# A graph network kernel: SyncE fetches one gathered column of every fourth group row by row, and the gathered rows get four buffers instead of two

## The chip, the cores and the metric

The kernel runs on one core of one Trainium2 chip. The metric is the device time of one execution in microseconds (us). The same program was run three times, and once more under the hardware profiler.

## The reference

12,500 nodes with 64 features, 400,000 edges sorted by target node. One message layer, then two layers of graph attention with 4 heads of 16 channels:

```
h = relu(layernorm(x));  msg = relu(h[src] + edge_attr @ Wl + bl)
x = x + (h + segment_sum(msg, dst)) @ Wn + bn
h = relu(layernorm(x))
each attention layer:  h' = h @ W.T
  alpha = leaky_relu(a_src[src] + a_dst[dst] + a_edge)
  softmax of alpha over the edges of one dst, then segment_sum(alpha * h'[src], dst)
  batch norm, relu (layer 2 adds its input first)
```

What matters here is `h[src]` and `h'[src]`: for each of the 400,000 edges, in each of three passes, one row of a node table is read (64 floats = 256 B in the message pass; 72 floats = 288 B in the attention passes: 4 heads of 17 sums and 4 scores).

## The kernel before

The edges are cut into 128 chunks of 3,125, one for each SBUF partition, and a chunk into 125 **groups** of 25 edges. A group is one step of every engine's loop: 128 x 25 edges. A **column** t of a group is the 128 edges that stand at place t of the 128 chunks.

There are three edge stages, each its own block: `message_edges`, and `attention_edges` for layer 0 and 1. Between them stand node stages, which the change leaves as they are. In an edge stage:

- GpSimd (POOL) gathers the table rows of a group with one indirect DMA for each column, 128 rows each (L766, L1392). In the message stage it gathers all G = 25 columns. In the attention stages it gathers FEW = 23, and TensorE picks the other PICKS = 2 from a copy of the table in SBUF by one-hot matmuls (L1411), which VectorE prepares and finishes (`make_hot`, `take_picked`). Rows land in `rows_g[k]`, k = group mod 2: two buffers. Before a group POOL waits for its indices and for the group before the last to be used up: `projected` in the message stage, `used` in the attention stages.
- SyncE (SP) loads the indices of the group four ahead as soon as a group is gathered (`more_idx`, L716, L1356), and the other inputs of the group two ahead as soon as a group is used (`more_attr`, L725; `more_inputs`, L1359 and L1360). Its instructions run in the written order: a wait holds up all that stands behind it.
- Message stage: TensorE multiplies the edge features (L802), waits for the gathered rows and adds them (L808), in two halves; ScalarE applies relu (L841), VectorE scans along the edges (L941), ScalarE writes out (L844, L846). In the first half of the groups VectorE also makes one-hot tiles (L949, L951) and TensorE counts edges with them.
- Attention stages: VectorE waits for the rows at L1513 (scores), ScalarE takes exponentials (L1435, L1436), VectorE multiplies (L1524, which signals `used`) and scans (L1527), then takes the picked rows of the next group (L1487, L1489) and makes its next one-hot tiles (L1480), with which TensorE picks.

The loops are over quads: `QUADS` = 31 turns of AHEAD = 4 groups, and one last group. The waits ahead of a group on POOL, before the change (message stage, attention stage):

```
pool.wait_ge(projected, READY + 2 * (4 * i + q) - 2)     # READY = 4
pool.wait_ge(used[k], 2 * i + q // 2 + 1)                # used starts at 1
```

Of the kernel before, what the change touches and what calls it, by code (L numbers as in the profile page):

```python
# [23 lines left out]
FEW = G - PICKS  # L24
PIECES = 3
# [80 lines left out]
class Memory:  # L106


    def __init__(self, nc, ctx, ins):
# [11 lines left out]

        self.turn = ctx.enter_context(nc.semaphore("turn"))
# [64 lines left out]
        self.idx = sb("idx", [P, AHEAD, G], U32)  # L187
        self.psum = ctx.enter_context(nc.psum_tensor("psum", [P, 4096], F32))
# [31 lines left out]
def run(eng, body):  # L220

    with eng.Fori(0, PAIRS) as i:
        for k in range(2):
            body(k, 2 * i + k, i)
    body(0, 2 * PAIRS, PAIRS)


# [5 lines left out]
def run_quads(eng, body):  # L233

    with eng.Fori(0, QUADS) as i:
        for q in range(AHEAD):
            body(q, 4 * i + q, i)
    body(0, 4 * QUADS, QUADS)


def run_halves(eng, first, between, second, close=None):

    for start, end, body in ((0, HALF, first), (HALF, PAIRS, second)):
        with eng.Fori(start, end) as i:
            for k in range(2):
                body(k, 2 * i + k, i)
            if close is not None:
                close(i)
        if start == 0:
            between()  # L250
    second(0, 2 * PAIRS, PAIRS)
# [377 lines left out]
def message_edges(nc, m, ctx, unordered):  # L629
# [11 lines left out]
    gathered = [sem(f"gathered{k}") for k in range(2)]  # L641
# [28 lines left out]
    rows_g = [m.area(k * G * D, G, D) for k in range(2)]  # L670
    at = 2 * G * D
    zeros = m.area(at, 500)
    pick_src = m.area(at + 500, GROUPS, PICKS, dt=I32)
    pick_place = m.area(at + 500 + GROUPS * PICKS, GROUPS, PICKS)
    at += G * D
# [6 lines left out]
    rows_out = [m.area(at + k * G * D, G, D) for k in range(2)]  # L682
    SPLIT = ((0, 13), (13, G))
# [4 lines left out]
    READY = 4  # L688
# [4 lines left out]
    dst_v = m.dst.rearrange("(p f) -> p f", p=P)  # L693
    out_v = m.edge_sums[0:E].rearrange("(p f) c -> p f c", p=P)
# [16 lines left out]
    with nc.Block() as blk:  # L711

        @blk.sync
        def _(sp):
            def load_idx(q, g):
                sp.dma_start(m.idx[:, q, :], src_v[:, bass.ds(g * G, G)]).then_inc(m.idx_in[q], 16)  # L716

            for q in range(AHEAD):
                load_idx(q, q)
            sp.dma_start(dst_all, dst_v).then_inc(dst_in, 16)  # L720
            sp.dma_start(ew_all, m.edge_w.rearrange("(p f) -> p f", p=P)).then_inc(ew_in, 16)

            def stream(edge_attr):
                def load_attr(k, g):
                    sp.dma_start(attr[k][0:D], edge_attr[:, bass.ds(g * G, G), :]).then_inc(attr_in[k], 16)  # L725

                def more_idx(q, i):
                    sp.wait_ge(gathered[q % 2], 16 * G * (2 * i + q // 2 + 1))
                    sp.sem_inc(m.turn, 1)
                    load_idx(q, 4 * i + q + AHEAD)  # L730

                def more_attr(q, i):
                    sp.wait_ge(projected, READY + 2 * (4 * i + q + 1))
                    sp.sem_inc(m.turn, 1)
                    load_attr(q % 2, 4 * i + q + 2)

                for k in range(2):
                    load_attr(k, k)
                with sp.Fori(0, QUADS - 1) as i:
                    for q in range(AHEAD):  # L740
                        more_idx(q, i)
                        more_attr(q, i)
                more_idx(0, QUADS - 1)
                for q in range(3):
                    more_attr(q, QUADS - 1)

            with sp.If(unordered < 1):
                stream(ins["edge_attr"])
            with sp.If(unordered > 0):
                stream(m.edge_attr)  # L750
            sp.wait_ge(adst_cleared, 48)

        @blk.gpsimd
        def _(pool):
# [5 lines left out]
            def body(q, g, i):  # L760
                k = q % 2
                pool.wait_ge(m.idx_in[q], 16 * (i + 1))
                pool.wait_ge(projected, READY + 2 * (4 * i + q) - 2)
                pool.sem_inc(m.turn, 1)
                for t in range(G):
                    pool.indirect_dma_start(rows_g[k][:, t, :], None, m.relu_table,  # L766
                                            bass.IndirectOffsetOnAxis(m.idx[:, q, t:t + 1], 0)).then_inc(gathered[k], 16)
# [11 lines left out]
            body(0, 4 * QUADS, QUADS)  # L779

        @blk.tensor
        def _(pe):
# [13 lines left out]
            def project(k, g, n):  # L796

                pe.wait_ge(attr_in[k], 16 * (n + 1))
                for half, (lo, hi) in enumerate(SPLIT):
# [4 lines left out]
                    if half == 0:  # L804
                        pe.wait_ge(gathered[k], 16 * G * (n + 1))
                    for t in range(lo, hi, BANK):
                        end = min(t + BANK, hi)
                        last_one = nc.tensor.matmul(proj[:, (t - lo) * D:(end - lo) * D], m.ident[:, :],  # L808
                                                    rows_g[k][:, t:end, :].rearrange("p g c -> p (g c)"),
                                                    start=False, stop=True)  # L810
# [10 lines left out]
            def first(k, g, n):  # L821
                project(k, g, n)
# [11 lines left out]
        def _(act):  # L834
            def body(k, g, n):
# [7 lines left out]
                act.wait_ge(scanned, g + 2)  # L843
                nc.scalar.activation(rows_out[k], sums[k][:, :, 1:W].rearrange("p c g -> p g c"), ACT.Copy).then_inc(rows_ready, 1)  # L844
# [3 lines left out]
            def close(i):  # L848

                for k in range(2):  # L850
                    act.wait_ge(stored[k], 16 * (i + 1))
# [17 lines left out]
            run_halves(act, body, between, body, close)  # L869
            act.wait_ge(stored[0], 16 * (PAIRS + 1))  # L870

        @blk.vector
        def _(dve):
# [10 lines left out]
            dve.sem_inc(relued, 1)  # L884

# [53 lines left out]
            def scan(k, g, n):  # L939
# [14 lines left out]
            def first(k, g, n):  # L954
                for slot in range(2):
                    make_hot(slot, 2 * g + slot, 2 * g + slot + 1)
                scan(k, g, n)

            def between():
                make_hot(0, GROUPS - 1, GROUPS)  # L960
# [227 lines left out]
def message_nodes(nc, m, ctx):  # L1188
# [18 lines left out]
    last_sums = m.area(3 * G * D + D * W, D, W)  # L1207
# [77 lines left out]
def attention_edges(nc, m, ctx, layer):  # L1285
# [10 lines left out]
    gathered = [sem(f"gathered{k}") for k in range(2)]  # L1296
# [26 lines left out]
    rows_g = [take(G, ROW) for _ in range(2)]  # L1323
# [19 lines left out]
    src_v = m.src.bitcast(U32).rearrange("(p f) -> p f", p=P)  # L1343
    w_v = m.edge_w.rearrange("(p f) -> p f", p=P)
# [6 lines left out]
    with nc.Block() as blk:  # L1351

        @blk.sync
        def _(sp):
# [6 lines left out]

            def more_idx(q, i):
                sp.wait_ge(gathered[q % 2], 16 * FEW * (2 * i + q // 2 + 1))
# [3 lines left out]
            def more_inputs(q, i):  # L1367
                sp.wait_ge(used[q % 2], 2 * i + q // 2 + 2)
                sp.sem_inc(m.turn, 1)
                load_inputs(q % 2, 4 * i + q + 2)  # L1370

# [4 lines left out]
            with sp.Fori(0, QUADS - 1) as i:  # L1376
                for q in range(AHEAD):
                    more_idx(q, i)
                    more_inputs(q, i)
            more_idx(0, QUADS - 1)  # L1380
# [4 lines left out]
        def _(pool):  # L1385
            def body(q, g, i):
                k = q % 2
                pool.wait_ge(m.idx_in[q], 16 * (i + 1) + idx_loads(q, layer + 1))
                pool.wait_ge(used[k], 2 * i + q // 2 + 1)
                pool.sem_inc(m.turn, 1)  # L1390
                for t in range(FEW):
                    pool.indirect_dma_start(rows_g[k][:, t, :], None, m.att_table,  # L1392
                                            bass.IndirectOffsetOnAxis(m.idx[:, q, t:t + 1], 0)).then_inc(gathered[k], 16)
# [29 lines left out]
        def _(act):  # L1423
# [8 lines left out]
            def body(k, g, n, more=True):  # L1432
# [4 lines left out]
                if more:  # L1437
                    lay_out(1 - k, g + 1, n + k)
                act.wait_ge(scanned, g + 2)
                nc.scalar.activation(rows_out[k][:, :, ACC:ROW], maxima[k][:, :, 1:W].rearrange("p h g -> p g h"), ACT.Copy)  # L1440
# [7 lines left out]
            with act.Fori(0, PAIRS) as i:  # L1448
                for k in range(2):
                    body(k, 2 * i + k, i)  # L1450

                for k in range(2):
                    act.wait_ge(stored[k], 16 * (i + 1))
            body(0, 2 * PAIRS, PAIRS, more=False)
            act.wait_ge(stored[0], 16 * (PAIRS + 1))

        @blk.vector
        def _(dve):
# [7 lines left out]
            for k in range(2):  # L1466
                dve.sem_inc(used[k], 1)
# [15 lines left out]
            def take_picked(k, g):  # L1483
                for c in range(PICKS):
# [4 lines left out]
                    nc.vector.tensor_reduce(rows_g[k][:, FEW + c, :], chosen.rearrange("p r c -> p c r"), AX.X, ALU.add)  # L1489
                    dve.drain()  # L1490

            def body(q, g, i, ahead=2):
                k, n = q % 2, 2 * i + q // 2
                take_picked(k, g)
# [17 lines left out]
                dve.wait_ge(gathered[k], 16 * FEW * (n + 1))  # L1512
                nc.vector.tensor_tensor(raw, rows_g[k][:, :, ACC:ROW].rearrange("p g h -> p h g"), edge_term, ALU.add)  # L1513
# [10 lines left out]
                nc.vector.tensor_tensor(by_head(terms)[:, :, :, 1:W], by_head(rows_g[k][:, :, 0:ACC].rearrange("p g c -> p c g")),  # L1524
# [309 lines left out]
```

## Time and profile before

| | |
|---|---|
| median of 3 runs | 12103.59 us (12098.70 to 12104.62) |
| profiled execution, its own time | 12106.36 us |
| its span, first to last instruction | 12104.4 us |
| mean granted TensorE clock | 0.747 |
| POOL busy | 8961.9 us, 74% of the span |
| TensorE matmuls / VectorE / ScalarE busy | 7451.0 / 5995.9 / 2618.5 us |
| indirect DMAs of the three edge stages | 3125 + 5750 |

Busy counts only the work of an instruction. For POOL's indirect DMAs the gap between two of them is listed apart as idle time with the releaser "issue": time in which the engine waited for nothing that the profile shows. An engine can so be occupied all the time and show 74%.

### The profile page before, as it was taken

The page shows a single profiled execution, that of the slowest core. Times are in us where ns is not written, and L with a number is a line of the kernel's source. Part 1 is how long each engine was busy: PE and PEld are TensorE (multiplying, and loading weights), DVE is VectorE, ACT ScalarE, POOL GpSimd, SP SyncE. Part 2 cuts the span into 40 slices and gives each one's busy share as a digit, 9 for nine tenths or more (in the row PEclk, how much of TensorE's full clock was granted, in tenths as well). Part 3 has the DMA queues.
Part 4 walks back from the last instruction along what each step waited for, and adds up shares of the span by engine and source line. Part 5 has one row for each costly group of instructions (what it writes and reads, how often), then busy time and mean ns, then how long its engine had stood idle before and what let it go on. Part 6 is the DMA issues. An engine that isn't in the chain of part 4 may idle for free. (4 is left out here: it accounts for less than half of the span.)

```text
span 12104.4 us, 101312 instructions
## 1 busy us (share of the span) xinstructions
PE 7451.0 (62%) x33423; PEld 4115.3 (34%) x33423; DVE 5995.9 (50%) x6201; ACT 2618.5 (22%) x2519; POOL 8961.9 (74%) x9383
## 2 busy tenths in 40 slices
PE   4555555444444467777777777735777777777772
PEld 3444444333333333333333333322333333333331
DVE  5555554111111256656565656534666566666664
ACT  1222221221222122222222222212222222222221
POOL 6777777777777767777777777767777777777775
PEclk7666666555555578888888888857888888888886
DMA  5333333333333122222222222212222222222222
GB/s 135 81 81 78 78 81 77 80 81 77 79 81 78 32 61 63 65 62 66 62 66 62 66 62 66 62 45 48 63 65 63 66 63 66 63 65 63 65 63 65
DMA packets 517923, 830.16 MB, mean 69 GB/s; under 512 B 306825, under 2 KB 311532, under 8 KB 508890
## 3 DMA queue, kind: packets, MB, share of 16 engines
q0 software_dynamic: 299968, 326.02, 15.1%
q10 hardware_dynamic: 75996, 339.90, 7.2%
q1 hardware_dynamic: 141918, 163.77, 6.0%
q8 instruction: 16, 0.26, 0.0%
q14 instruction: 25, 0.20, 0.0%
HBM read 471.99 MB, written 361.81 MB: 69 GB/s over the span
## 5 line engine op out<-in xcount | busy, mean ns | idle before, releaser
L1392 POOL DMA_INDIRECT work<-att_table,idx x5750 | 5461.8, 950 | 1796.1 <-issue 1752.7
L766 POOL DMA_INDIRECT work<-relu_table,idx x3125 | 2963.6, 948 | 961.4 <-issue 952.5
L808 PE MATMUL psum<-work,ident 128*128 128x512 f32 x1000 | 746.3, 902 | 1760.0 <-DMA work<-relu_table,idx 1760.0
L941 DVE TENSOR_TENSOR_SCAN work<-work,psum 128x1664 f32<-128x1664 f32 x125 | 452.6, 3621 | 2642.9 <-ACT psum L841 2642.9
L1411 PE MATMUL psum<-h_nodes,dst_hi 128*128 128x504 bf16 x6000 | 1746.8, 462 | 12.1 <-DVE dst_hi L1480 12.1
L1402 PE MATMUL psum<-ident,chunk_tmp 128*128 128x128 f32 x1000 | 305.5, 461 | 2102.7 <-DVE chunk_tmp L1475 2102.7
L1411 PE MATMUL psum<-h_nodes,dst_lo 128*128 128x504 bf16 x6000 | 1315.9, 376 | 0.0
L802 PE MATMUL psum<-w_edge,stream 65*128 65x64 f32 x6250 | 1054.0, 345 | 172.2 <-ACT psum L841 172.2
L802 PEld LDWEIGHTS psum<-w_edge,stream 65*128 65x128 f32 x6250 | 1015.0, 257 | 332.5 <-ACT psum L841 330.9
L1524 DVE TENSOR_TENSOR psum<-work,psum 128x1700 f32<-128x1700 f32 x250 | 810.2, 3241 | 480.0 <-ACT work L1436 480.0
L1411 PEld LDWEIGHTS psum<-h_nodes,dst_hi 128*128 128x128 bf16 x6000 | 715.4, 119 | 974.8 <-issue 555.3
L1513 DVE TENSOR_TENSOR work<-work 128x100 f32<-128x100 f32 x250 | 83.4, 334 | 1921.1 <-DMA work<-att_table,idx 1920.7
L1411 PE MATMUL psum<-one_hot,dst_lo 128*128 128x504 bf16 x4500 | 997.1, 376 | 0.0
L1411 PE MATMUL psum<-one_hot,dst_hi 128*128 128x504 bf16 x4500 | 997.1, 376 | 0.0
L808 PEld LDWEIGHTS psum<-work,ident 128*128 128x128 f32 x1000 | 295.6, 325 | 2036.8 <-DMA work<-relu_table,idx 1779.9
L1402 PEld LDWEIGHTS psum<-ident,chunk_tmp 128*128 128x128 f32 x1000 | 231.8, 322 | 2223.6 <-DVE chunk_tmp L1475 2223.6
L1527 DVE TENSOR_TENSOR_SCAN work<-work,psum 128x1768 f32<-128x1768 f32 x250 | 959.2, 3837 | 22.8
L1441 ACT ACTIVATE work<-work 128x1700 f32<-128x1700 f32 x250 | 853.4, 3413 | 0.0
L1411 PEld LDWEIGHTS psum<-h_nodes,dst_lo 128*128 128x128 bf16 x6000 | 587.0, 98 | 688.0
L1435 ACT ACTIVATE psum<-work 128x100 f32<-128x100 f32 x250 | 64.4, 258 | 3354.5 <-DVE work L1522 3354.5
L841 ACT ACTIVATE psum<-psum 128x832 f32<-128x832 f32 x250 | 205.4, 822 | 2358.6 <-PE psum L808 2358.6
L1411 PEld LDWEIGHTS psum<-one_hot,dst_hi 128*128 128x128 bf16 x4500 | 440.3, 98 | 516.0
(254 smaller groups left out, 7435.8 us busy)
## 6 DMA issues: line engine op xcount, KB each, us to landing
edge_rows<-work ACTq DMA_DIRECT2D x250, 900.0 KB, 3.7
stream<-in_edge_attr SPq DMA_DIRECT2D x125, 800.0 KB
edge_sums<-work ACTq DMA_DIRECT2D x125, 800.0 KB, 3.3
work<-att_table,idx POOLq DMA_INDIRECT x5750, 2.5
work<-relu_table,idx POOLq DMA_INDIRECT x3125
work<-adst_edges SPq DMA_DIRECT2D x250, 50.0 KB
work<-att_table SPq DMA_DIRECT2D x2, 3528.0 KB, 14.9
adst_edges<-work ACTq DMA_DIRECT2D x1, 6250.0 KB
```

The lines of the kernel that those rows point to most:

```text
L766: pool.indirect_dma_start(rows_g[k][:, t, :], None, m.relu_table, bass.IndirectOffsetOnAxis(m.idx[:, q, t:t + 1], 0)).then_inc(gathered[k] ...
L802: nc.tensor.matmul(proj[:, (t - lo) * D:(t - lo + 1) * D], attr[k][:, t, :], m.w_edge[:, :], start=(t - lo) % BANK == 0, stop=False)
L808: last_one = nc.tensor.matmul(proj[:, (t - lo) * D:(end - lo) * D], m.ident[:, :], rows_g[k][:, t:end, :].rearrange("p g c -> p (g c)"), s ...
L841: nc.scalar.activation(terms[:, :, 1 + lo:1 + hi], proj[:, 0:(hi - lo) * D].rearrange("p (g c) -> p c g", c=D), ACT.Relu).then_inc(relued, 1)
L941: nc.vector.tensor_tensor_scan(sums[k].rearrange("p c g -> p (c g)"), keeps.rearrange("p c g -> p (c g)"), terms.rearrange("p c g -> p (c ...
L1392: pool.indirect_dma_start(rows_g[k][:, t, :], None, m.att_table, bass.IndirectOffsetOnAxis(m.idx[:, q, t:t + 1], 0)).then_inc(gathered[k], 16)
L1402: done = nc.tensor.matmul(ps_lane[:, c, :], lane[:, c, :], m.ident[:, :], start=True, stop=True)
L1411: done = nc.tensor.matmul(ps_rows[c], hots[c][:, b, :], pieces[:, :, piece, :], start=b == 0 and piece == 0, stop=b == RUNS - 1 and piece ...
L1441: nc.scalar.activation(rows_out[k][:, :, 0:ACC], sums[k][:, :, 1:W].rearrange("p c g -> p g c"), ACT.Copy).then_inc(rows_ready, 1)
L1513: nc.vector.tensor_tensor(raw, rows_g[k][:, :, ACC:ROW].rearrange("p g h -> p h g"), edge_term, ALU.add)
L1524: nc.vector.tensor_tensor(by_head(terms)[:, :, :, 1:W], by_head(rows_g[k][:, :, 0:ACC].rearrange("p g c -> p c g")), along(weights[:, :, 1 ...
L1527: nc.vector.tensor_tensor_scan(flat(sums[k]), flat(factors), flat(terms), 0.0, ALU.mult, ALU.add).then_inc(scanned, 1)
```

## The change

In every quad, group 4i (q = 0) gets its last gathered column not from POOL but from SyncE. POOL issues 24 instead of 25 indirect DMAs for such a group in the message stage, 22 instead of 23 in the attention stages; groups q = 1, 2, 3 and the last group are as before. SyncE loads the 128 node numbers of that column into one partition (`row_idx`, one DMA of 128 separate 4-byte elements a quad), reads them into registers in four portions of LOADS = 32, and issues one plain DMA for each row, with an address worked out from the register. The portion q of quad i + 1 is issued after `more_idx` and `more_attr` (or `more_inputs`) of group q of quad i; the four portions of quad 0 stand ahead of the loop. TensorE (message) or VectorE (attention) waits in group 4i for `rows_in` as well.

`rows_g` has four buffers instead of two (in the attention stages three of them lie in the stream area), so POOL waits for the group four back. ScalarE waits for its store of two groups ago right before it writes the output buffer again, no longer at the end of every pair of groups. The counting part of the message stage runs in whole quads: 60 groups take two one-hot tiles each, and the last five tiles (before: one) are made and counted in the pause between the halves.

```diff
+def alone(q):
+    return q == 0
+def tiles_of(q, last, whole):
+    return whole if last or not alone(q) else whole - 1
+def fetch_rows(nc, m, sp, rows, column, table, lo, done):
+    for start in range(lo, lo + ROWS, LOADS):          # ROWS = 32
+        _, nodes = nc.values_load_multi_w_load_instructions(
+            m.row_idx[0:1, start:start + LOADS], engines=[mybir.EngineType.SP], ...)
+        for e, node in enumerate(nodes):
+            sp.dma_start(rows[start + e:start + e + 1, column, :], table[bass.ds(node, 1), :]).then_inc(done, 16)
...
-                with sp.Fori(0, QUADS - 1) as i:
+                for q in range(AHEAD):
+                    more_rows(q, 0)
+                load_row_idx(4)
+                with sp.Fori(0, QUADS - 2) as i:
                     for q in range(AHEAD):
                         more_idx(q, i)
                         more_attr(q, i)
+                        more_rows(q, i + 1)
+                    load_row_idx(4 * i + 8)
...
-                pool.wait_ge(projected, READY + 2 * (4 * i + q) - 2)
+                pool.wait_ge(projected, 2 * (4 * i + q) + 2)          # READY = 8
                 pool.sem_inc(m.turn, 1)
-                for t in range(G):
-                    pool.indirect_dma_start(rows_g[k][:, t, :], ...)
+                for t in range(tiles_of(q, last, G)):
+                    pool.indirect_dma_start(rows_g[q][:, t, :], ...)
...
                     if half == 0:
-                        pe.wait_ge(gathered[k], 16 * G * (n + 1))
+                        pe.wait_ge(gathered[q], 16 * tiles_before(q, i, last, G))
+                        if alone(q) and not last:
+                            pe.wait_ge(rows_in, 16 * P * (i + 1))
...
             def between():
-                count_up(0, GROUPS, close=True)
+                for nth in range(8 * QHALF + 1, GROUPS + 1):
+                    count_up((nth - 1) % 2, nth, close=nth == GROUPS)
...
-                dve.wait_ge(gathered[k], 16 * FEW * (n + 1))
+                dve.wait_ge(gathered[q], 16 * (tiles_before(q, i, last, FEW) + tiles_earlier(q, layer)))
+                if alone(q) and not last:
+                    dve.wait_ge(rows_in, 16 * P * (i + 1))
```

## Rows read from the trace of the kernel before

**Rows 1.** The page: busy time of each engine over the span
```profile
PE 7451.0 (62%) x33423; PEld 4115.3 (34%) x33423; DVE 5995.9 (50%) x6201; ACT 2618.5 (22%) x2519; POOL 8961.9 (74%) x9383
```

**Rows 2.** The page, costliest groups: busy, mean ns | idle before, releaser
```profile
L1392 POOL DMA_INDIRECT work<-att_table,idx x5750 | 5461.8, 950 | 1796.1 <-issue 1752.7
L766 POOL DMA_INDIRECT work<-relu_table,idx x3125 | 2963.6, 948 | 961.4 <-issue 952.5
```

**Rows 3.** Waits of POOL and SP: total us, times, longest
```profile
POOL work L1392 <- DMA idx<-src_ordered: 43.4, 2, 31.8
...
SPq L1364 <- DMA work<-att_table,idx: 4973.9, 242, 28.9
...
SPq L1369 <- DVE psum L1524: 1706.3, 246, 28.2
```

**Rows 4.** Timeline of attention layer 0, gathers around SP's issues: start us, us
```profile
5034.42 1.01 POOL L1392 DMA_INDIRECT work<-att_table,idx  x1 [0.31 <-issue]
5034.54 0.34 SPq L1356 DMA_DIRECT2D idx<-src_ordered  x1
...
5035.74 1.04 POOL L1392 DMA_INDIRECT work<-att_table,idx  x1 [0.30 <-issue]
...
5041.73 0.33 SPq L1359 DMA_DIRECT2D work<-adst_edges  x1
...
5042.09 0.94 POOL L1392 DMA_INDIRECT work<-att_table,idx  x1 [0.30 <-issue]
5042.15 0.38 SPq L1360 DMA_DIRECT2D work<-edge_w_ordered  x1
5043.34 0.95 POOL L1392 DMA_INDIRECT work<-att_table,idx  x1 [0.30 <-issue]
```

**Rows 5.** SP's instructions on L1359: duration ns min/median/max
```profile
L1359 SPq MOVE work<-adst_edges x240: 29/29/29, 4351.3 to 11739.7; - x120
L1359 SPq FUSED_REGOPS  x120: 55/58/65, 4351.2 to 11681.7; - x120
```

**Rows 6.** The one register load on SP, L1795: duration ns min/median/max
```profile
L1795 SPq TENSOR_LOAD <-unordered x1: 472/472/472, 51.4 to 51.4; - x1
```

**Rows 7.** Timelines of ACT and SP at the start: DMAs that touch one partition
```profile
3.46 0.69 ACTq L358 DMA_DIRECT2D w_edge<-in_L_gnn_bl  x1
4.19 0.47 ACTq L358 DMA_DIRECT2D w_node<-in_L_gnn_Wn  x1
...
4.54 0.25 SPq L325 DMA_DIRECT2D x_nodes<-in_x  x1
4.84 0.43 SPq L321 DMA_DIRECT2D x_nodes<-in_x  x1
```

**Rows 8.** DMA to landing of SP's index loads, L1356
```profile
DMA to landing us min/median/max: 1.6/1.7/2.4
```

**Rows 9.** Timeline of attention layer 0, one group's chain
```profile
5034.33 0.33 DVE L1513 TENSOR_TENSOR work<-work 128x100 f32<-128x100 f32 x1 [7.51 <-DMA work<-att_table,idx]
...
5038.22 3.25 DVE L1524 TENSOR_TENSOR psum<-work,psum 128x1700 f32<-128x1700 f32 x1 [1.92 <-ACT work L1436]
...
5051.64 2.02 DVE L1480 TENSOR_TENSOR dst_lo<-psum,run_of 128x1792 bf16<-128x1792 f32 x1
...
5069.89 3.99 PE L1411 MATMUL psum<-one_hot,dst_lo 128*128 128x504 bf16 x18
...
5076.81 0.68 DVE L1487 TENSOR_TENSOR work<-psum,pick_mask 128x504 f32<-128x504 f32 x1 [0.23 <-issue]
...
5080.71 2.02 DVE L1480 TENSOR_TENSOR dst_lo<-psum,run_of 128x1792 bf16<-128x1792 f32 x1
```

**Rows 10.** Timeline of the message stage, from landed rows to `projected`
```profile
2040.64 3.14 PE L808 MATMUL psum<-work,ident 128*128 128x512 f32 x4 [1.15 <-DMA work<-relu_table,idx]
...
2053.01 0.48 SPq L725 DMA_DIRECT2D stream<-in_edge_attr  x1
```

**Rows 11.** Timeline, first gather of attention layer 0
```profile
4311.73 0.96 POOL L1392 DMA_INDIRECT work<-att_table,idx  x1 [31.84 <-DMA idx<-src_ordered]
```

More of the change, by code:

```diff
@@ L24 @@
 FEW = G - PICKS
+ROWS = P // AHEAD
+LOADS = 32
+QHALF = QUADS // 2
 PIECES = 3
@@ L120, in __init__ @@
         self.idx_in = [ctx.enter_context(nc.semaphore(f"idx_in{q}")) for q in range(AHEAD)]
+        self.row_idx_in = ctx.enter_context(nc.semaphore("row_idx_in"))
+        self.gathered = [ctx.enter_context(nc.semaphore(f"gathered{q}")) for q in range(AHEAD)]
         self.turn = ctx.enter_context(nc.semaphore("turn"))
@@ L217, in area @@
         return v
[L220 to L225, printed above, removed]
 def idx_loads(q, passes):
@@ L237, in run_quads, with run_halves, tiles_before, tiles_in @@
             body(q, 4 * i + q, i)
-    body(0, 4 * QUADS, QUADS)
-def run_halves(eng, first, between, second, close=None):
-    for start, end, body in ((0, HALF, first), (HALF, PAIRS, second)):
+    body(0, 4 * QUADS, QUADS, last=True)
+def run_halves(eng, first, between, second):
+    for start, end, body in ((0, QHALF, first), (QHALF, QUADS, second)):
         with eng.Fori(start, end) as i:
[L245 to L248, printed above, removed]
+            for q in range(AHEAD):
+                body(q, 4 * i + q, i)
         if start == 0:
             between()
-    second(0, 2 * PAIRS, PAIRS)
+    second(0, 4 * QUADS, QUADS, last=True)
+def alone(q):
+    return q == 0
+def tiles_of(q, last, whole):
+    return whole if last or not alone(q) else whole - 1
+def tiles_before(q, i, last, whole):
+    return i * tiles_of(q, False, whole) + tiles_of(q, last, whole)
+def tiles_in(q, whole):
+    return QUADS * tiles_of(q, False, whole) + (whole if q == 0 else 0)
+def tiles_earlier(q, layer):
+    return tiles_in(q, G) + layer * tiles_in(q, FEW)
+def fetch_rows(nc, m, sp, rows, column, table, lo, done):
+    for start in range(lo, lo + ROWS, LOADS):
+        _, nodes = nc.values_load_multi_w_load_instructions(
+            m.row_idx[0:1, start:start + LOADS], engines=[mybir.EngineType.SP], min_val=0, max_val=N - 1,
+            skip_runtime_bounds_check_because="they are numbers of nodes")
+        for e, node in enumerate(nodes):
+            sp.dma_start(rows[start + e:start + e + 1, column, :], table[bass.ds(node, 1), :]).then_inc(done, 16)
 def layer_norm(nc, dve, x, y, sq, stat, cols, std_wanted, std_ready, nth):
@@ L640, in message_edges @@
     attr_in = [sem(f"attr_in{k}") for k in range(2)]
-    gathered = [sem(f"gathered{k}") for k in range(2)]
+    gathered = m.gathered
+    rows_in = sem("rows_in")
     projected = sem("projected")
@@ L669, in message_edges @@
     attr = [m.area(k * G * P, G, P, parts=D + 1, of=m.stream) for k in range(2)]
[L670 to L675, printed above, removed]
+    rows_g = [m.area(q * G * D, G, D) for q in range(AHEAD)]
+    at = AHEAD * G * D
     keeps = m.area(at, D, W)
@@ L742, in stream @@
                         more_attr(q, i)
+                        more_rows(q, i + 1)
+                    load_row_idx(4 * i + 8)
+                for q in range(AHEAD):
+                    more_idx(q, QUADS - 2)
+                    more_attr(q, QUADS - 2)
+                    more_rows(q, QUADS - 1)
                 more_idx(0, QUADS - 1)
@@ L778, in _ @@
             between()
-            body(0, 4 * QUADS, QUADS)
+            body(0, 4 * QUADS, QUADS, last=True)
         @blk.tensor
@@ L834, in _, with body @@
         def _(act):
-            def body(k, g, n):
+            def body(q, g, i, last=False):
+                k = q % 2
                 act.wait_ge(scanned, g + 1)
@@ L884, in _ @@
             dve.sem_inc(relued, 1)
+            for k in range(2):
+                dve.sem_inc(stored[k], 16)
             dve.wait_ge(dst_in, 16)
@@ L952, in make_hot, with first @@
                                         along(lanes, 1, G), ALU.is_equal).then_inc(hot, 1)
-            def first(k, g, n):
+            def first(q, g, i):
                 for slot in range(2):
                     make_hot(slot, 2 * g + slot, 2 * g + slot + 1)
-                scan(k, g, n)
+                scan(q, g, i)
             def between():
-                make_hot(0, GROUPS - 1, GROUPS)
+                for nth in range(8 * QHALF + 1, GROUPS + 1):
+                    make_hot((nth - 1) % 2, nth - 1, nth)
                 dve.wait_ge(counts_closed, 1)
@@ L1295, in attention_edges @@
     inputs_in = [sem(f"inputs_in{k}") for k in range(2)]
-    gathered = [sem(f"gathered{k}") for k in range(2)]
+    gathered = m.gathered
+    rows_in = sem("rows_in")
     used = [sem(f"used{k}") for k in range(2)]
@@ L1322, in attention_edges @@
     maxima = [take(H, W) for _ in range(2)]
-    rows_g = [take(G, ROW) for _ in range(2)]
+    rows_g = [take(G, ROW)] + [m.area(q * G * ROW, G, ROW, of=m.stream) for q in range(AHEAD - 1)]
     rows_out = [take(G, ROW) for _ in range(2)]
@@ L1375, in _ @@
                 load_inputs(k, k)
-            with sp.Fori(0, QUADS - 1) as i:
+            load_row_idx(0)
+            for q in range(AHEAD):
+                more_rows(q, 0)
+            load_row_idx(4)
+            with sp.Fori(0, QUADS - 2) as i:
                 for q in range(AHEAD):
@@ L1379, in _ @@
                     more_inputs(q, i)
+                    more_rows(q, i + 1)
+                load_row_idx(4 * i + 8)
+            for q in range(AHEAD):
+                more_idx(q, QUADS - 2)
+                more_inputs(q, QUADS - 2)
+                more_rows(q, QUADS - 1)
             more_idx(0, QUADS - 1)
@@ L1430, in lay_out, with body @@
                 nc.scalar.activation(adst_s[:, :, 1:W], adst_in[k].rearrange("p g h -> p h g"), ACT.Copy).then_inc(laid_out, 1)
-            def body(k, g, n, more=True):
+            def body(q, g, i, last=False):
+                k, n = q % 2, 2 * i + q // 2
                 act.wait_ge(scores_ready, g + 1)
@@ L1436, in body @@
                 nc.scalar.activation(by_head(factors), along(args[:, 0, :, :], 2, HC), ACT.Exp).then_inc(exps_ready, 1)
-                if more:
+                if not last:
                     lay_out(1 - k, g + 1, n + k)
                 act.wait_ge(scanned, g + 2)
+                act.wait_ge(stored[k], 16 * (n + 1))
                 nc.scalar.activation(rows_out[k][:, :, ACC:ROW], maxima[k][:, :, 1:W].rearrange("p h g -> p g h"), ACT.Copy)
@@ L1447, in _ @@
             lay_out(0, 0, 0)
[L1448 to L1455, printed above, removed]
+            run_quads(act, body)
+            act.wait_ge(stored[0], 16 * (PAIRS + 2))
+            act.wait_ge(stored[1], 16 * (PAIRS + 1))
         @blk.vector
```

88 lines of the change are left out of this document (56 added, 32 removed).

## The prediction

> **What bounds the kernel now.** I read the busy line first, then the groups of POOL's gathers, then who waited for whom, then the timeline of single groups. By busy time POOL leads with 74%, TensorE has 62% [rows 1]. That looks loose, but in POOL's two gather groups nearly all idle time is "issue", not a wait [rows 2]: the reader is to add the two. In the attention stages a gather occupies POOL for (5461.8 + 1752.7) / 5750 = 1.2547 us, in the message stage for (2963.6 + 952.5) / 3125 = 1.2532 us. All 8,875 gathers so take 11,131 us of a span of 12,104 us. Outside of that POOL waits for indices in two places, 43.4 us, both at the start of an attention stage, the longest 31.8 us [rows 3]; no wait for a free buffer (`projected`, `used`) shows at all. So in all three edge stages POOL alone sets the pace, 25 x 1.2532 = 31.3 us a group in the message stage and 23 x 1.2547 = 28.9 us in the attention stages. Everything else, SP too, waits for it: SP's queue spends 4,974 us of the attention stages on landed gathers and 1,706 us on VectorE [rows 3].
>
> **What the change removes.** 31 gathers in each edge stage: 31 x 1.2532 + 62 x 1.2547 = 38.8 + 77.8 = 116.6 us, all of it on the path that sets the end. This holds as long as POOL stays the bound.
>
> **The four buffers and the later store wait.** Worth nothing by themselves, since POOL never waits for a buffer now. They are a reserve: POOL can be three groups, some 86 to 94 us, ahead of the engines that use the rows. ScalarE's moved wait for its store is on no path to POOL. The five tiles in the pause between the halves move work within VectorE and TensorE, four tiles more there, about 25 us of late start for one group, covered by the same reserve. Were POOL still two buffers deep, this pause would cost part of those 25 us once.
>
> **What the change adds, on SP.** Each quad, 128 rows, which are four register loads of 32 values and 128 times address arithmetic and an issue. The cost of one row, c, has three parts.
> - Arithmetic: FUSED_REGOPS 0.058 and MOVE 0.029 [rows 5]. Between the DMAs of L1359 and L1360 lie 0.09 us in which only a MOVE runs (5041.73 + 0.33 to 5042.15, [rows 4]), so 0.03 us go to each instruction boundary. Together 0.15 us.
> - The issue: 0.33 us for a DMA of 128 partitions by SP [rows 4]; 0.25 us for one that touches a single partition [rows 7]. Speaking against it, ScalarE's load of exactly one row of 64 floats took 0.69 us [rows 7], though its neighbour of 64 partitions also took 0.47 us, while SP was issuing too. I take 0.34 us, because SP has the queue nearly to itself here; ends 0.25 and 0.69.
> - The register load: one value took 0.472 us [rows 6]. No row shows one of 32 values. If the values come for nothing once the first is there, it is 0.472 / 32 = 0.015 us a row; if each costs a whole load, 0.47 us. I take 0.2 us, a little under the middle, since the fixed part of the instruction comes once.
>
> So c = 0.15 + 0.34 + 0.2 = 0.69 us, with ends of 0.42 and 1.31 us.
>
> The Trainium skill ("Runtime: NRT & Kernel Launch", section "Instruction fetch mechanics") puts register loads, there from HBM, at about 200 ns a register even in bulk; no run here shows it; c would be the same 0.69 us. The page "DMA: Bandwidth & Descriptors" (section "Latency and other measured facts") gives a load a floor of about 600 ns, where the trace has 472 ns [rows 6]; if that were the price of every value, c would be 1.09 us, and the outcome the first rival below.
>
> **How much SP can take.** The worst that SP can do is a closed ring: rows land, the group is used, SP sees that, issues index and input loads and the next 32 rows, four times, and the rows of the next quad land. Its length is 128 c, plus the other issues, plus one landing (1.7 us, [rows 8]), plus the time from landed rows to SP's release.
> - Message: that last part is 2040.64 to 2053.01 = 12.4 us [rows 10]; the other issues are four times about 1.1 us and 0.4 us for `row_idx`. Ring 128 c + 19 us = 107 us, against 99 x 1.2532 = 124.1 us that POOL needs for the quad. POOL is the bound up to c = 0.82.
> - Attention: 5034.33 to 5038.22 + 3.25 = 7.1 us [rows 9], other issues 6.2 us. Ring 128 c + 15 us = 103 us, against 91 x 1.2547 = 114.2 us. Bound up to c = 0.775; even with before's 92 x 1.2547 = 115.4 us at c = 0.784.
>
> Two checks on the attention stages, the tighter ones. First, rows of portion 3 are issued only when group 4i + 3 is used, 7.1 us after its gathers; then 1.4 + 32 x 0.69 + 1.7 = 25 us more, so they land 32 us after those gathers, 5 us later than POOL's 22 gathers (27.6 us). VectorE starts that group 5 us late; now it idles 7.5 us there [rows 9]. A late VectorE can catch up: its ring with TensorE is 5053.66 to 5073.88 for the picking matmuls, then 5076.81 to 5082.73 for the second pick and the tiles, 20.2 + 5.9 = 26.1 us [rows 9], under 28.9. A quad with late rows takes 3 x 26.1 + 7.1 + 25 = 110.6 us, still under 114.2. Second, the start: SP's 128 rows for group 0 begin some 2 us of other loads and one landing of 1.7 us after the first gather, at about 4315.5; they land at 4315.5 + 88.3 + 1.7 = 4405.5, group 0 is used at 4412.6. POOL wants its buffer for group 4 after 91 gathers, at 4311.73 + 114.2 = 4425.9 [rows 11]. 13 us to spare, then a lateness of some 50 us that shrinks by 3.6 us a quad and never reaches POOL. Were the cover gone, it would be the first rival.
>
> **Does SP's traffic slow POOL?** A gather beside SP's L1359 and L1360 keeps its pace (5042.09 to 5043.03, 0.94 us). The two at 5034.42 and 5035.74, beside SP's index load, took 1.01 and 1.04 us [rows 4]; but VectorE's burst at 5034.33 [rows 9] begins there as well. I take 0; the bounds are 0 and 0.1 us on every gather that falls beside rows.
>
> **The sum.** The profiled execution took 12,106.4 us (span 12,104.4), 2.8 us above the median of the three runs. 12,106.4 - 116.6 = 11,989.8; against the median 12,103.6 - 116.6 = 11,987 us, 0.96% faster.
>
> **The rivals.**
> 1. *SP becomes the bound* (the other side). Place: the ring above; price: what c exceeds 0.784 us in the attention stages and 0.83 in the message stage. At c = 0.9 the message quad takes 134.2 us instead of 125.3, the attention quad 130.2 instead of 115.4: 31 x 8.9 + 62 x 14.8 = 1,194 us more, 13,300 us. At c = 0.95 it is 13,890, at 0.85 about 12,700. For it: a single value's load at 0.47 us, and the 0.69 us of the one-row DMA; either one alone, at its upper end, brings it about. Against: both have to be read as the whole price in a place where part of it stems from something else. Chance 0.18.
> 2. *POOL's gathers get slower beside the row DMAs.* With c = 0.69, rows are being issued for 88 of 114 us. If every gather beside them took 0.1 us more, 8,782 x 0.77 x 0.1 = 676 us, 12,660 us. The gain is gone at 0.0133 us a gather. For it: the two gathers at 1.01 and 1.04 us; against: the one beside L1360. The likeliest form is a few hundredths on some gathers, 12,030 to 12,130 us. Chance 0.07, of which 0.02 faster, 0.03 same, 0.02 slower.
> 3. *One row DMA at a time.* If SP's DMAs did not overlap, each row would cost its landing of 1.7 us: quads of 237 and 233 us, 22,800 us. Against it: L1360 is issued 0.42 us after L1359 [rows 4]. Chance 0.01.
> 4. *Hidden*: the removed gathers give nothing because another engine holds the pace, 12,104 us. The nearest is VectorE's ring, 26.1 us, under the 28.7 us that remain. Chance 0.01.
>
> The same page "DMA: Bandwidth & Descriptors" (sections "Anatomy of one DMA" and "Rules for kernel authors") speaks against the change: a fixed cost of about 2 us for every DMA, and small transfers to be put together. Paid one after the other that is the third rival, with quads of 275 and 271 us and about 26,400 us in all; the issues 0.42 us apart [rows 4] show that landings overlap, and what counts here is the sequencer's issue time alone.
>
> **How the numbers follow.** Forecast chance 0.73, time 11,987 us. Its own range is 11,960 to 12,020 us: 10 us less if some gathers that are stretched now go, 30 more for small stalls at the stage starts. The range that holds 8 in 10 adds the mild form of rival 2 and a c just past its limit: 11,960 to 12,130. Outside is most of rival 1. No change to within 0.2%, 24 us, cannot be told from a measurement. Faster: 0.73 + 0.02 = 0.75. Same: 0.03 + 0.01 = 0.04. Slower: 0.18 + 0.02 + 0.01 = 0.21.
>
> **What the profile after would show.** POOL with 3094 + 5688 gathers at the same spacing, its idle time still "issue", none for `projected` or `used`. SP's row DMAs at most 0.77 us apart on average, and SP still waiting for `used` in each portion. VectorE's L1513 in group 4i released by SP's DMA, a few us late. Wrong would be: POOL waiting for VectorE (L1524) or TensorE (L808), with SP's rows back to back all through the quad; that is rival 1, and the length of the register load or of the row's issue then says which part of c was too low. Gathers above 0.95 us while rows are issued would be rival 2.

## The result, and the profile after

The change takes 11,983.5 us (median of 4 runs, 11,982.2 to 11,983.8) against 12,104.1 us: ratio 0.9901, 95% interval 0.9884 to 0.9918, 120.6 us less. The forecast was 11,987 us. The profiled execution took 11,983.4 us.

The page of the kernel after, POOL's three groups of gathers (busy us, mean ns | idle before, releaser), which answer to [rows 2]. The attention gathers stand in two groups now, since three of their four buffers lie in the stream area:

```profile
L1471 POOL DMA_INDIRECT stream<-att_table,idx x4278 | 4057.9, 949 | 1304.8 <-issue 1304.5
L819 POOL DMA_INDIRECT work<-relu_table,idx x3094 | 2933.9, 948 | 952.5 <-issue 943.6
...
L1471 POOL DMA_INDIRECT work<-att_table,idx x1410 | 1337.5, 949 | 472.4 <-issue 429.4
```

The reader is to do the same sum as before. 3,094 gathers at 1.2532 us and 5,688 at 1.2534 us are 11,007 us, against 11,131 us. 116.6 us of the difference are the 93 gathers that are gone. The other 7 us are the spacing in the attention stages, 1.2534 instead of 1.2547 us. In the trace of before 278 attention gathers took more than 985 ns, in that of after 174; in both traces every one of them overlaps one of VectorE's instructions of under 1 us. Why there are fewer was not tried, and e1 and e7 below gain nothing of this kind. The two profiled executions are 123 us apart, so the node stages took about 1 us back. Idle time is "issue" as before: in the edge stages POOL waits for no buffer, and for indices only at the two places that it waited at before, 43.0 us in all.

SP's row DMAs and register loads in the trace after (duration ns min/median/max), which answer to [rows 5] and [rows 6]:

```profile
L284 SPq FUSED_REGOPS  x11904: 37/37/51, 59.2 to 11636.8; - x199
...
L284 SPq DMA_DIRECT2D work<-att_table x7936: 224/228/981, 4278.5 to 11636.9; - x199
...
...
L280 SPq TENSOR_LOAD <-row_idx x372: 1889/2072/2364, 57.3 to 11620.8; - x186
```

And one portion on the timeline, beside POOL and VectorE, with the end of the portion before it:

```profile
5082.90 14.23 SPq L284 DMA_DIRECT2D work<-att_table  x32
...
5097.37 0.94 POOL L1471 DMA_INDIRECT work<-att_table,idx  x1 [0.30 <-issue]
...
5104.42 3.25 DVE L1604 TENSOR_TENSOR psum<-work,psum 128x1700 f32<-128x1700 f32 x1 [1.92 <-ACT work L1516]
...
5107.92 0.36 SPq L1420 DMA_DIRECT2D work<-adst_edges  x1
5108.37 0.38 SPq L1421 DMA_DIRECT2D work<-edge_w_ordered  x1
...
5111.19 14.37 SPq L284 DMA_DIRECT2D work<-att_table  x32
...
5113.63 0.95 POOL L1471 DMA_INDIRECT stream<-att_table,idx  x1 [0.30 <-issue]
5114.89 0.94 POOL L1471 DMA_INDIRECT stream<-att_table,idx  x1 [0.30 <-issue]
...
5128.70 0.33 DVE L1593 TENSOR_TENSOR work<-stream,work 128x100 f32<-128x100 f32 x1 [4.16 <-DMA stream<-att_table,idx]
5128.91 0.36 SPq L1417 DMA_DIRECT2D idx<-src_ordered  x1
```

SP is released when VectorE has used a group (5107.67), loads its inputs, spends 2.4 us on the register load, issues 32 rows in 14.4 us and is done at 5125.6. Then it waits for POOL's gathers, until 5128.9. So a row costs SP 14.4 / 32 + 2.3 / 32 = 0.45 + 0.07 = 0.52 us, where the prediction took 0.69. The gathers beside the rows keep their pace.

Who waited for the rows (the engine waiting, its releaser: total us, times, longest):

```profile
PE psum L864 <- DMA work<-relu_table: 289.9, 21, 39.6
...
DVE work L1593 <- DMA work<-att_table: 68.6, 2, 34.7
```

In the attention stages the rows were what VectorE waited for in only two groups, the first of each stage. That does not mean that they came ahead of the gathers in the 60 others. In the second quad of layer 0:

```profile
4413.15 0.95 POOL L1471 DMA_INDIRECT work<-att_table,idx  x1 [0.31 <-issue]
...
4425.02 14.22 SPq L284 DMA_DIRECT2D work<-att_table  x32
...
4442.09 0.33 DVE L1593 TENSOR_TENSOR work<-work 128x100 f32<-128x100 f32 x1 [0.27 <-issue]
```

SP issued the last row 25.1 us after POOL's last gather of the group had ended (4439.24 and 4414.10). VectorE did not wait, because it was itself behind from the first group on. The distance was 38 us in the first quad, then 25, 20, 16, 11, 6 and 1 us; from the eighth quad on SP ended 1 to 2 us ahead of the gather (5097.13 and 5098.31 in the portion above). In the message stage the rows were the last to come in 21 of 31 groups. PE's 289.9 us are its whole idle time there: it waited 22.4 us at the most and 1760.0 us in 125 groups before the change as well, for gathers alone. Apart from the first group, the rows came less than 1 us after the gathers.

### The profile page after: what moved, and what is told of

The parts are those of the page before. It is cut to its first block and busy times, and to the rows that moved or that the text cites. A ratio compares the mean times of both kernels' runs of the same rounds, so it can differ in the third digit from the quotient of the medians.

```text
span 11981.5 us, 137240 instructions
## 1 busy us (share of the span) xinstructions
PE 7495.5 (63%) x33423; PEld 4153.9 (35%) x33423; DVE 5993.1 (50%) x6201; ACT 2540.5 (21%) x2457; POOL 8864.6 (74%) x9290
## 5 line engine op out<-in xcount | busy, mean ns | idle before, releaser
L1471 POOL DMA_INDIRECT stream<-att_table,idx x4278 | 4057.9, 949 | 1304.8 <-issue 1304.5
L819 POOL DMA_INDIRECT work<-relu_table,idx x3094 | 2933.9, 948 | 952.5 <-issue 943.6
L1471 POOL DMA_INDIRECT work<-att_table,idx x1410 | 1337.5, 949 | 472.4 <-issue 429.4
L856 PE MATMUL psum<-w_edge,stream 65*128 65x64 f32 x6250 | 1089.7, 353 | 176.4 <-ACT psum L899 176.4
L856 PEld LDWEIGHTS psum<-w_edge,stream 65*128 65x128 f32 x6250 | 1050.3, 265 | 338.0 <-ACT psum L899 336.3
L1604 DVE TENSOR_TENSOR psum<-stream,psum 128x1700 f32<-128x1700 f32 x186 | 603.0, 3242 | 357.1 <-ACT work L1516 357.1
L1593 DVE TENSOR_TENSOR work<-stream,work 128x100 f32<-128x100 f32 x186 | 62.1, 334 | 1133.2 <-DMA stream<-att_table,idx 1129.2
```

The lines of the kernel that those rows point to most:

```text
L819: pool.indirect_dma_start(rows_g[q][:, t, :], None, m.relu_table, bass.IndirectOffsetOnAxis(m.idx[:, q, t:t + 1], 0)).then_inc(gathered[q] ...
L856: nc.tensor.matmul(proj[:, (t - lo) * D:(t - lo + 1) * D], attr[k][:, t, :], m.w_edge[:, :], start=(t - lo) % BANK == 0, stop=False)
L1471: pool.indirect_dma_start(rows_g[q][:, t, :], None, m.att_table, bass.IndirectOffsetOnAxis(m.idx[:, q, t:t + 1], 0)).then_inc(gathered[q], 16)
```

## The experiments

Each compares with the kernel before in runs on the same chip. These were three chips: one for e1, e2, e3 and e7, where the kernel before took 12,074.5 us (19 runs), one for e4, e5 and e6 (12,076.1 us, 7 runs) and one for e8 (12,078.2 us, 7 runs). In the runs of the result it took 12,104.1 us. So ratios are to be compared, not times, and a time named in an expectation is some 28 us too high for these chips, in the theory and in the rival alike.

**e1: everything but SyncE's rows.**
```diff
 def alone(q):
-    return q == 0
+    return False
...
-            load_row_idx(0)
-            for q in range(AHEAD):
-                more_rows(q, 0)
```


> Everything of the change but SyncE's rows: POOL gathers all columns again. Theory (POOL sets the pace, a buffer is only a reserve): 8,875 gathers as before, 12,104 us, at most 7 us less if the gathers stretched beside VectorE's burst get fewer. Rival (the buffers or the later store wait bring part of the gain): 12,090 us or less.

Measured: ratio 1.0000 (0.9991 to 1.0010), 12,074.3 us. Four buffers, the later store wait and the five tiles in the pause together are worth nothing, neither way. (12,074 us is under the 12,090 us of the rival only because of the chip; the ratio leaves at most 0.1% to it.)

**e2: both fetch.** SP issues its rows into a spare tile, POOL gathers all columns.
```diff
+        self.spare = sb("spare", [P, ROW])
...
 def tiles_of(q, last, whole):
-    return whole if last or not alone(q) else whole - 1
+    return whole
...
-                fetch_rows(nc, m, sp, rows_g[0], FEW - 1, m.att_table, q * ROWS, rows_in)
+                fetch_rows(nc, m, sp, m.spare[:, :].rearrange("p (a c) -> p a c", a=1), 0, m.att_table, q * ROWS, rows_in)
```


> SyncE issues all its 11,904 row DMAs, but into a spare tile, and POOL gathers all columns too; the waits for the rows stay. The result is that of the reference. Theory (SP's traffic costs POOL nothing): the time of the kernel with the buffers only, within 5 us. Rival (gathers get slower beside row DMAs): more; 0.01 us on a gather would be 89 us, 12,190 us.

Measured: 0.9998 (0.9988 to 1.0008), 12,071.0 us, 3 us under e1. The gathers of the attention stages in e1 and in e2, from the groups by line of each:

```profile
L1464 POOL DMA_INDIRECT stream<-att_table,idx x4278 | 4048.3, 946 | 1303.7 <-issue 1303.7
```
```profile
L1472 POOL DMA_INDIRECT stream<-att_table,idx x4278 | 4046.0, 946 | 1304.0 <-issue 1304.0
```

946 ns with and without the row DMAs beside them (11,904 in all three stages). The row DMAs cost POOL nothing that these runs resolve.

**e7: nobody fetches the column.** This part of the computation is left out, and so are both waits for `rows_in`, TensorE's too.
```diff
 def fetch_rows(nc, m, sp, rows, column, table, lo, done):
+    return
     for start in range(lo, lo + ROWS, LOADS):
...
-                if alone(q) and not last:
-                    dve.wait_ge(rows_in, 16 * P * (i + 1))
```


> The 93 columns are fetched by nobody: neither POOL nor SyncE, and no wait for rows; the column holds old data, so this part of the computation is left out. Theory (93 gathers are the whole gain, the rows cost nothing): 11,983 us within 3 us. Rival (the rows cost something that the gain hides, the late group or the traffic): 11,975 us or less.

Measured: 0.9904 (0.9888 to 0.9921), 11,958.0 us: 116.3 us less than e1, which is 93 gathers of 1.2507 us, their spacing in e1. The change itself stands at 0.9901, so the gain is that of the gathers that are gone, and fetching the rows by SP adds nothing to the time that these ratios resolve. (11,983 us in the expectation is a time of the result's level; 11,958 us is therefore not a case for its rival.)

**e3, e4, e8: a dearer row on SP.** The one edit is the number of values in a register load.
```diff
-LOADS = 32
+LOADS = 1      # e3;  2 in e4, 4 in e8
```


> The only edit is one value for each register load. A row then costs SP 0.44 us (spacing of the rows now) + 0.47 + some 0.03 = 0.94 us. Theory (ring of 128 c + 19 us in the message stage and 128 c + 15 us in the attention stages): quads of 139 and 135 us against 125.3 and 115.4 of before, 31 x 14 + 62 x 20 = 1,670 us more than before: 13,770 us, POOL waiting for the buffer. Rival (the reserve of four buffers absorbs it, or loads overlap with issues): 11,984 us, or anything under 12,500.

> Two values for each register load: the load of one took 0.472 us and that of 32 took 2.07, so one of two should take 0.52 and a row cost SP 0.44 + 0.26 + 0.02 = 0.72 us. Theory (the limit is 0.775 us in the attention stages, below it SP's time is free): 11,984 us within 5 us, though SP spends 25 us more a quad. Rival (SP's time counts before that, through the rows that come later): 12,010 us or more.

> Four values for each register load. Loads of one, two and 32 values took 0.50, 0.73 and 2.07 us beside the row DMAs; one of four should take about 0.85 us with 0.09 us around it, so a row costs SP 0.44 + 0.235 = 0.68 us, close to the 0.69 us that the prediction took. Theory (the ring: 128 x 0.68 + 15 = 102 us is under the 114 us of the attention quad, so SP's time is free): the ratio of the change itself, 0.990. Rival (the limit lies lower than 0.775 us and two values a load were only further past it): 0.995 or more, with POOL waiting for buffers.

Measured: e3 1.2052 (1.2028 to 1.2076), 14,551.9 us; e4 1.0572 (1.0551 to 1.0593), 12,766.8 us; e8 0.9902 (0.9885 to 0.9918), 11,959.4 us. The register loads of e3, e4 and e8, in this order:

```profile
L280 SPq TENSOR_LOAD <-row_idx x11904: 284/496/1406, 56.9 to 14227.3; - x199
```
```profile
L280 SPq TENSOR_LOAD <-row_idx x5952: 492/732/2196, 57.7 to 12444.4; - x199
```
```profile
L280 SPq TENSOR_LOAD <-row_idx x2976: 323/557/1122, 58.0 to 11613.4; - x199
```

And two waits of POOL in e3 that neither the kernel before nor the change has: `used` from VectorE's L1604, and indices all through the stages (total us, times, longest):

```profile
POOL work L1471 <- DVE psum L1604: 678.9, 62, 23.5
POOL stream L1471 <- DMA idx<-src_ordered: 556.0, 120, 5.6
```

The first is the wait that the prediction named as the sign of a bound SP. The second it did not name: `more_idx` of a group stands behind the 32 rows of the group before it in SP's order, so the index loads come late as well.

The turn of a quad in e3, then one portion of SP in e3 and one in e4, from the end of the input loads to the end of the rows:

```profile
5941.78 30.58 SPq L284 DMA_DIRECT2D work<-att_table  x32
...
5973.30 0.33 DVE L1593 TENSOR_TENSOR work<-work 128x100 f32<-128x100 f32 x1 [39.43 <-DMA work<-att_table]
...
5977.19 3.20 DVE L1604 TENSOR_TENSOR psum<-work,psum 128x1700 f32<-128x1700 f32 x1 [1.92 <-ACT work L1516]
...
5980.62 0.36 SPq L1420 DMA_DIRECT2D work<-adst_edges  x1
...
5981.19 0.94 POOL L1471 DMA_INDIRECT work<-att_table,idx  x1 [10.51 <-DVE psum L1604]
```

```profile
6049.63 0.36 SPq L1421 DMA_DIRECT2D work<-edge_w_ordered  x1
6050.67 31.05 SPq L284 DMA_DIRECT2D work<-att_table  x32
6081.99 0.36 SPq L1417 DMA_DIRECT2D idx<-src_ordered  x1
```
```profile
6061.17 0.38 SPq L1421 DMA_DIRECT2D work<-edge_w_ordered  x1
6062.43 25.38 SPq L284 DMA_DIRECT2D work<-att_table  x32
6088.02 0.59 SPq L1424 DMA_DIRECT2D row_idx<-src_ordered  x1
```

In e3 SP goes straight from the rows to the next group's loads, but for one place in each quad: there the last row lands 0.9 us after its issue (5972.36 and 5973.30), VectorE uses the group until 5980.39, and SP, which waited for that, goes on at 5980.62. That closes the ring of the prediction. c is (6081.99 - 6049.99) / 32 = 1.00 us, in e4 (6088.02 - 6061.55) / 32 = 0.83, and 0.84 to 0.85 us over all portions of a stage. In e8 a portion is:

```profile
6037.82 0.38 SPq L1421 DMA_DIRECT2D work<-edge_w_ordered  x1
6038.90 18.49 SPq L284 DMA_DIRECT2D work<-att_table  x32
```

19.2 / 32 = 0.60 us. Against the ring of the prediction, with the length of a quad from POOL's first to its last gather of a stage, less the last group, over 31:

| | c | message: ring, quad | attention: ring, quad |
|---|---|---|---|
| e8 | 0.60 | 96, (POOL 124) | 92, (POOL 114) |
| e4 | 0.85 | 128, 126.7 | 124, 123.2 |
| e3 | 1.00 | 147, 146.3 | 143, 142.2 |

So the ring holds within about 1%, and below its limit SP's time is free: e8 spends some 10 us a quad more on SP than the change ((0.60 - 0.52) x 128) and has its ratio. Its rows were the last to come in all 62 attention groups that take them, and POOL still waits for no buffer there. VectorE's wait in e8:

```profile
DVE work L1593 <- DMA work<-att_table: 414.1, 62, 45.0
```

The forecasts of e3 (13,770 us) and e4 (11,984 us) failed in c. For e3 it was 0.94 and is 1.00 us: the load took 0.50 instead of 0.47, and the issue 0.26 instead of 0.23. For e4 a line through the loads of one and of 32 values (0.472 and 2.07 us) gave 0.52 for two; with the gaps around each load that made c = 0.72, under the limit. The load takes 0.73, and c is 0.85, over it. Against e1's quads (125.1 and 115.1 us) the longer quads explain all but some 140 us of either run. These were in no sum: they lie at the ends of the stages, where POOL waits for the engines that are further behind it than before.

**e5: two buffers, with SyncE's rows.** The buffer of group 4i + 4 is now free only when group 4i + 2 is used, so the 128 rows go out in two portions of 64. The waits for the group four back become waits for the group two back (not shown).
```diff
-    rows_g = [m.area(q * G * D, G, D) for q in range(AHEAD)]
+    rows_g = [m.area(q % 2 * G * D, G, D) for q in range(AHEAD)]
...
-                    fetch_rows(nc, m, sp, rows_g[0], G - 1, m.relu_table, q * ROWS, rows_in)
+                    if q > 1:
+                        for part in (2 * q - 4, 2 * q - 3):
+                            fetch_rows(nc, m, sp, rows_g[0], G - 1, m.relu_table, part * ROWS, rows_in)
...
```


> SyncE's rows with two buffers: the buffer of group 4i + 4 is free only when group 4i + 2 is used, so SP issues 64 rows after group 4i + 2 and 64 after group 4i + 3. Theory (the reserve is needed): the rows come 43 us after the gathers of group 4i + 3, 15 us late, and a quad's chain in the attention stages is 7.1 + 3 x 26.1 + 1.4 + 64 x 0.51 + 1.7 = 121 us against 114 now: 62 x 7 us and some 40 us at each stage start, about 12,500 us. Rival (two buffers would do, the gain is that of the moved gathers alone): 11,984 us, up to 12,030 with the pause between the halves.

Measured: 1.0454 (1.0433 to 1.0475), 12,624.3 us. Attention quads of 124.2 us (expected 121), message quads of 124.6 us, within 1 us of POOL's own pace. The timeline of a quad's turn:

```profile
6025.26 29.82 SPq L284 DMA_DIRECT2D work<-att_table  x64
6045.82 3.24 DVE L1609 TENSOR_TENSOR psum<-stream,psum 128x1700 f32<-128x1700 f32 x1 [1.92 <-ACT work L1521]
...
6056.39 0.38 SPq L1424 DMA_DIRECT2D work<-edge_w_ordered  x1
6060.64 29.09 SPq L284 DMA_DIRECT2D work<-att_table  x64
6089.94 0.61 SPq L1427 DMA_DIRECT2D row_idx<-src_ordered  x1
6090.80 0.33 DVE L1598 TENSOR_TENSOR work<-work 128x100 f32<-128x100 f32 x1 [21.80 <-DMA work<-att_table]
...
6094.68 3.20 DVE L1609 TENSOR_TENSOR psum<-work,psum 128x1700 f32<-128x1700 f32 x1 [1.92 <-ACT work L1521]
...
6098.69 0.94 POOL L1476 DMA_INDIRECT work<-att_table,idx  x1 [10.47 <-DVE psum L1609]
```

It reads from top to bottom as one chain: 128 rows in two portions, VectorE idle for 21.8 us until they land, POOL idle for 10.5 us until VectorE has used the group. The expectation (12,500 us) had the chain go through the use of group 4i + 3. That ends at 6049.06, while SP is busy with its first 64 rows until 6055.08: SP is 6 us late there, and the quads are 3 us longer than expected. The reserve is what lets the rows be late; the same number of rows costs nothing with four buffers and 550 us with two, where SP also has only half of each quad to issue them in.

**e6: ScalarE does the same for group 4i + 2.** It loads its own 128 node numbers and issues 32 rows in each group: some before it waits for the scan, the rest after its store.
```diff
 def alone(q):
-    return q == 0
+    return q in (0, 2)
...
+                if fetch and q != 2:
+                    more.take((q + 2) % 4)
+                    more.issue(0, 12)
                 act.wait_ge(scanned, g + 2)
...
                 act.dma_start(out_v[:, bass.ds(g * G, G), :], rows_out[k]).then_inc(stored[k], 16)
+                if fetch:
...
+                    more.issue(0 if q == 2 else 12, ROWS)
```


> A version that goes on: ScalarE fetches the last gathered column of group 4i + 2 in the same way, 32 rows in each of its group bodies, split into portions that stand where it waits anyway; SyncE does group 4i as before. Theory (POOL is the only bound): another 93 gathers less, 11,983 - 93 x 1.2535 = 11,867 us. Rival (ScalarE, with 32 x 0.5 = 16 us more a group in a body that already waits for VectorE twice, becomes the bound, or SP's and ScalarE's issues hold each other up): more than 11,960 us, POOL waiting for buffers.

Measured: 0.9808 (0.9792 to 0.9824), 11,842.0 us, 234 us less than before. The change's ratio gives 12,076 x 0.9901 = 11,956 us on this chip, so it is 114 us less than that too. (11,867 us in the expectation is again of the result's level.) ScalarE's rows and SP's overlap in time:

```profile
6009.16 14.29 SPq L286 DMA_DIRECT2D work<-att_table  x32
...
6013.73 0.40 ACTq L1587 DMA_DIRECT2D edge_rows<-work  x1
6018.26 11.71 ACTq L310 DMA_DIRECT2D stream<-att_table  x29
```

32 rows take SP 14.29 us here and 14.37 us when ScalarE issues none: its issues are not held up.

## Why the prediction was right

- *POOL alone sets the pace*: shown. 93 gathers less gave 0.9904 with no rows at all (e7), and another 93 gave as much again (e6).
- *116.6 us*: measured 120.6, and 116.3 between e1 and e7. That 11,987 us came out 3.5 us from the measured median is luck in part: the interval of the ratio is 20 us wide to either side, and the attention gathers that run closer together, 7 us, stood in the prediction's range and not in its sum.
- *Buffers and store wait worth nothing by themselves, but needed as a reserve*: shown by e1 and e5 (for the buffers; the store wait was not tried alone). The only price that the prediction put on the reserve was the pause between the halves, 25 us once. Its real work lies elsewhere: the rows' lateness in every quad, some 550 us.
- *c = 0.69 us*: too high. It is 0.52. The issue was 0.228 us in the median and not 0.34, as in the one-partition row of [rows 7] rather than ScalarE's 0.69; the load 0.07 and not 0.2. The third term was too low: arithmetic, gaps and the few long issues (up to 0.98 us) come to 0.22 and not 0.15. The total stays under 0.775, so the sum didn't change. The value for the load was a choice between 0.015 and 0.47, and the ring's limit of 0.775 lay inside the ends of c, 0.42 to 1.31: that it fell on the near side was not worked out from a row.
- *The ring and its limit*: the model holds at c = 0.85 and 1.00 us, and at 0.60 us nothing is paid. Where exactly between 0.60 and 0.85 it turns was not tried.
- *Rows land 5 us late* in the attention stages: wrong for the change, where from the eighth quad on they come a little ahead of the gathers. *The start*: right in kind. A lateness at the start shrinks quad by quad, by about 5 us and not 3.6. The first group's rows were in 66 us after POOL's first gather (4339.4 and 4273.0), not 94. POOL wanted the buffer of group 0 again at 4386.9, when VectorE had been done with it for 40 us (4346.5); the prediction had 13 us to spare.
- *Rival 1* (SP the bound) is a real kernel: it is this change with one or two values a load. I gave it 0.18, and what kept it off is that one instruction loads 32 values. By its own price, 0.47 us a value, c would be 0.96 us and the time by the ring some 14,000 us; e3 is that kernel, 14,552 us.
- *Rival 2* (slower gathers): excluded by e2 to within 0.1%. The two slow gathers of [rows 4] were not SP's doing either, as far as the trace of before can tell: in the message stage the 121 gathers beside SP's index load took 946 ns in the mean, the others 948, while all 278 slow attention gathers overlap short instructions of VectorE, as at 5034.33 in [rows 9]; of all 5,750 only 1,652 do.
- *Rival 3*: rows are issued 0.45 us apart and the last one lands about 1 us after its issue (0.9 in e3, 1.1 in e5; the prediction took 1.7), so they overlap. The fixed 2 us that the prediction set beside it are given by the Trainium skill ("DMA: Bandwidth & Descriptors", "Anatomy of one DMA") for DMAs that GpSimd issues; SP's rows here stayed under that. *Rival 4*: nothing hidden (e7).
- The Trainium skill's 200 ns a register ("Runtime: NRT & Kernel Launch", "Instruction fetch mechanics") is for loads from HBM; from SBUF in bulk the trace has 2,072 / 32 = 65 ns. Against the floor of 600 ns ("DMA: Bandwidth & Descriptors", "Latency and other measured facts") the median for one value was 496 ns here (e3).

## What to carry to other kernels

When one queue's instructions back to back are the whole time, and its idle time is "issue", only their number counts; look for a queue with free time, price one unit of the work there, and compare the closed ring (work, landing, use, release) with the bound's own period. Below the limit the work was free and above it every unit was paid: e8 and e4 are 0.25 us a row apart, and 7% of the time. A second queue's work that comes late needs buffers deep enough for its lateness, even when the present kernel never waits for one. And look at what else that queue carries: in e3 its index loads came late with the rows.

## What was not expected of the hardware

- A register load of two values took longer (median 732 ns, with two row DMAs after each load) than one of four (557 ns) or of one (496 ns). Why was not found; SP is saturated in the kernels with one and two values and not in that with four.
- A DMA of one row of 256 or 288 B by SP issues in 228 ns in the median, and in 258 to 259 ns when register loads of one or two values stand between.
- The same gathers do not always run equally close together. In the message stage they are busy 948 ns in the traces of before, after and e4, and 946 ns in the seven others; from before to e1 the spacing goes from 1.2532 to 1.2507 us ([rows 2]; (2956.3 + 952.1) / 3125). Over 8,875 gathers that is 20 to 30 us, a quarter of what the change brings. It is not the chip alone: e4 ran on the chip of e5 and e6, and there the kernel before took 12,100 us in one run and 12,073 to 12,078 us in six. What sets it stays open. The gathers in e4 and in e5:

```profile
L819 POOL DMA_INDIRECT work<-relu_table,idx x3094 | 2932.6, 948 | 1035.1 <-issue 922.7 <-PE psum L864 60.6 <-DMA idx<-src_ordered 42.9
```
```profile
L821 POOL DMA_INDIRECT work<-relu_table,idx x3094 | 2926.7, 946 | 975.5 <-issue 935.9 <-PE psum L866 30.6 <-DVEq L939 8.9
```
